# A table stage that also sorts keys: more table pieces ahead of each turn, keys shifted on chip, and their stores moved from SP's queue to POOL's

## The chip, the cores and the metric

The kernel runs on one core of one Trainium2 chip. The metric is the device time of one execution in microseconds (us), median of three runs. Five engines take part: PE (TensorE), DVE (VectorE), ACT (ScalarE), POOL (GpSimd) and SP (SyncE, which here only issues transfers).

## The reference

Four graph layers over 3125 nodes of 128 features and 100000 edges follow one another. The change lies in the preparation of the first:

```python
h = relu(layernorm(x))
proj = jnp.einsum('nd,rdo->nro', h, W_r)          # 32 relations: the table
k_base = (h @ Wk1)[src] + k_rel[edge_type] + Wk_b
scores = (jnp.sum(q * k_base, -1)[:, None] + q @ v_rule.T) * scale
attn = softmax of scores over equal (edge_type, dst)
out = segment_sum(proj[src, edge_type] * attn_mean[:, None], dst)
```

An edge needs `proj[src, edge_type]` and `h @ Wk1` of its source. The edges must also stand in the order of destination and type, so that the softmax over equal pairs becomes a scan.

## The kernel before

**The table.** `fuse_tables` writes a table to HBM that holds, for each node and each relation, the key part of the node and its projected row side by side. It is made in 200 pieces: 25 tiles of 128 nodes times 8 groups of 4 relations. One piece is two matmul instructions of PE (128x128 against 128x512 in float32, L581) into one of 3 PSUM banks, two copies of ACT (L596 and L597) into one of 6 slots in SBUF, and one store of 512 KB that SP issues (L612). PE waits before piece c until ACT has copied piece c - 3. ACT waits before piece c until the store of piece c - 6 has landed.

**The sort.** In the same block DVE sorts 131072 keys, one for each edge and padding, which lie in SBUF as 128 rows of 1024. It begins with 55 exchanges inside the rows. An exchange is one minimum and one maximum over 128x512 (L416, L417). Then come 14 moves. In each, PE turns the keys with eight transposes (L449), ACT copies one half out of PSUM (`copy_upper`, L456), and DVE does `top + 1` exchanges: `level + 1` of them after an even move, 10 after an odd one. There are seven levels of two moves. Ahead of every even move DVE also multiplies the keys by signs (L408). Two buffers, `type_keys` and `sort_keys`, take turns.

**The order on the engines.** PE, ACT and DVE each work strictly in program order. The list `done` says how many pieces are ahead of each turn in the programs of PE and of ACT. Ahead of turn 0 stand 50 pieces. Each level then puts `level + 1` pieces ahead of its odd turn (the two entries are both counted from the same start, the count at the even turn), and 11 ahead of the next even one. So `done` is 0, 50, 51, 62, 64, 75, 78, 89, 93, 104, 109, 120, 126, 137, 144, 200: 144 pieces stand ahead of the last turn, 56 behind it. ACT takes the pieces of a move first, then `copy_upper`.

**The key stores.** The sorted keys are needed in HBM twice: as they are, and shifted by one place (each key's predecessor in the whole order), because the next stage, `sorted_fields`, gathers rows of both with POOL (L640) and compares neighbours. SP issues these stores (`store_keys`, L556 to L562) ahead of the store of piece 148. First it waits until DVE has finished the sort. The shifted copy goes out as a store of 127 rows to an address that is one key further on, one of 1023 keys, and one of a single zero. The block ends when all pieces and all keys are stored; then every engine goes on to `sorted_fields`.

Of the kernel before, what the change touches and what calls it, by code (L numbers as in the profile page):

```python
# [29 lines left out]
P = 128  # L30
# [10 lines left out]
def ceil_div(a, b):  # L41
    return -(-a // b)
# [110 lines left out]
def wide(ap, at, n):  # L153

    u = ap.unsqueeze(at)
    shape = list(u.shape)
    shape[at] = n
    return u.to_broadcast(shape)
# [165 lines left out]
KEYS = 1024  # L324
# [4 lines left out]
MOVES = 14  # L329
# [202 lines left out]
def fuse_tables(net, hT, KN, fused):  # L532


    nc, NT, R = net.nc, net.NT, net.R
    WRf = net.WR[:, :, :].rearrange("p r o -> p (r o)")
    PER = R * D // 512
    ALL = NT * PER
    BANKS, SLOTS = 3, 6
    done = [0, 50]  # L540
    for level in range(7):
        done += [done[-1] + level + 1, done[-1] + level + 12]
    done = done[:MOVES + 1] + [ALL]
    with ExitStack() as sc:
        so = Sorter(net, sc, net.type_keys)
        so.place(sc)
        PO = net.sb(sc, "fused_rows", [P, SLOTS, 4, 2 * D])
        pP = net.ps(sc, "proj_ps", [P, BANKS, 512])
        net.loops += 1
        made, copied = net.loop_sem("proj_made"), net.loop_sem("proj_copied")  # L550
        stored = [net.loop_sem(f"proj_stored{k}") for k in range(SLOTS)]
        def store_keys(sp):

            sp.wait_ge(net.dve_done.sem, net.dve_done.after(1))
            last = net.sorted_types[1].rearrange("c q -> (c q)")
            sp.dma_start(net.sorted_types[0].rearrange("(p c) q -> p (c q)", p=P), so.now()  # L556
                         ).then_inc(net.stored.sem, 16)
            sp.dma_start(last[1:(P - 1) * KEYS + 1].rearrange("(p f) -> p f", p=P - 1), so.now()[0:P - 1, :]
                         ).then_inc(net.stored.sem, 16)
            sp.dma_start(last[(P - 1) * KEYS + 1:P * KEYS].rearrange("(p f) -> p f", p=1),  # L560
                         so.now()[P - 1:P, 0:KEYS - 1]).then_inc(net.stored.sem, 16)
            sp.dma_start(last[0:1].rearrange("(p f) -> p f", p=1), net.zero[0:1, 0:1]).then_inc(net.stored.sem, 16)  # L562

        rows_of = fused.rearrange("(u p j r) o -> u j p r o", p=P, r=4, j=PER)
        with nc.Block() as block:
            @block.vector
            def _(dve):
                link = net.dve.on(dve)
                so.signs(dve, link, net.step_i[:, 0:1])
                for part in so.vector(dve, link):  # L570
                    pass
                dve.sem_inc(net.dve_done.sem, 1)

            @block.tensor
            def _(pe):
                def project(move):
                    for c in range(done[move], done[move + 1]):
                        u, j = divmod(c, PER)
                        if c >= BANKS:
                            pe.wait_ge(copied.sem, copied.after(c - BANKS + 1))  # L580
                        pe.matmul(pP[:, c % BANKS, :], hT[:, u * P:(u + 1) * P], WRf[:, j * 512:(j + 1) * 512],  # L581
                                  start=True, stop=True).then_inc(made.sem, 1)

                for move in range(MOVES):
                    project(move)
                    so.turn_keys(pe, move)
                project(MOVES)

            @block.scalar
            def _(act):  # L590
                def take(move):
                    for c in range(done[move], done[move + 1]):
                        act.wait_ge(made.sem, made.after(c + 1))
                        if c >= SLOTS:
                            act.wait_ge(stored[c % SLOTS].sem, stored[c % SLOTS].after(16 * (c // SLOTS)))
                        act.copy(PO[:, c % SLOTS, :, 0:D], wide(KN[:, c // PER, :], 1, 4))  # L596
                        act.copy(PO[:, c % SLOTS, :, D:2 * D], pP[:, c % BANKS, :].rearrange("p (r o) -> p r o", o=D)  # L597
                                 ).then_inc(copied.sem, 1)

                for move in range(MOVES):  # L600
                    take(move)
                    so.copy_upper(act, move)
                take(MOVES)

            @block.sync
            def _(sp):
                for c in range(ALL):
                    u, j = divmod(c, PER)
                    if c == done[MOVES] + 4:
                        store_keys(sp)  # L610
                    sp.wait_ge(copied.sem, copied.after(c + 1))
                    sp.dma_start(rows_of[u, j], PO[:, c % SLOTS, :, :]).then_inc(stored[c % SLOTS].sem, 16)  # L612
                for k in range(SLOTS):
                    sp.wait_ge(stored[k].sem, stored[k].after(16 * ceil_div(ALL - k, SLOTS)))
                sp.wait_ge(net.stored.sem, net.stored.after(64))

    net.dve_done.passed(1)
    net.stored.passed(64)


def sorted_fields(net):
# [1726 lines left out]
def build(nc, a, out):  # L2348
    N, E, R = a["x"].shape[0], a["src"].shape[0], a["L0_gnn_W_r"].shape[0]
    with ExitStack() as ctx:  # L2350
# [39 lines left out]
        with ExitStack() as l0:  # L2390
# [18 lines left out]
            with ExitStack() as sc:  # L2409
                net.WR = net.sb(sc, "W_r", [P, R, D])  # L2410
                hT = net.sb(sc, "hT", [P, net.NP])
                KN = net.sb(sc, "node_tmp", [P, NT, D])
                with ExitStack() as sc2:
                    BX = net.sb(sc2, "BX", [P, R + net.NR])
                    rule_terms(net, a, BX)

                    inverse_root(net, net.st[:, 1, :], net.st[:, 0, :])
                    scale_relu(net, net.H[:, :, :], net.acc[:, :, 0:D], net.st)
                    turn_nodes(net, net.H, hT)
                    project(net, hT, net.WB[:, 0:2 * D], 2 * D, [  # L2420
                        (0, D, lambda t: net.QX[:, t, 0:D], net.vec["bq0"]),
                        (D, 2 * D, lambda t: KN[:, t, :], None)])
                    qT = net.H[:, :, :].rearrange("p t d -> p (t d)")
                    turn_nodes(net, net.QX[:, :, 0:D], qT)
                    project(net, qT, BX[:, :], R + net.NR, [
                        (0, R + net.NR, lambda t: net.QX[:, t, D:D + R + net.NR], None)])
                fuse_tables(net, hT, KN, fused)
# [232 lines left out]
```

## Time and profile before

| | |
|---|---|
| median of 3 runs | 5821.67 us (5816.56 to 5823.78) |
| the profiled execution, its own time | 5815.26 us |
| its span, first to last instruction | 5813.5 us |
| mean granted clock of TensorE, share of full | 0.734 |
| DVE busy | 4011.6 us, 69% |
| PE busy | 3326.5 us, 57% |
| POOL busy | 2476.7 us, 43% |
| ACT busy | 2062.6 us, 35% |
| moved by DMA | 955.07 MB, mean 164 GB/s |

The shares are averages over many stages. The block that the change touches runs from about 180 us to about 534 us, and no engine works on anything else in it. The profile's account of the chain that ended last reaches back only to the last DVE instruction, so this stage must be read from its own waits and from the timeline.

### The profile page before, as it was taken

How to read it: one execution, taken by the hardware profiler on the slowest of the kernel's cores; microseconds unless marked ns; L12 is line 12 of the kernel's file. 1: busy time of each engine (PE TensorE's matmuls, PEld its weight loads, DVE VectorE, ACT ScalarE, POOL GpSimd, SP SyncE). 2: the span in 40 equal slices, each digit the busy share in tenths (PEclk: the TensorE clock that was granted, in tenths of full speed). 3: DMA queues.
4: the chain of work that ended last, by engine and by line, in shares of the span. 5: the costliest groups of instructions: out<-in, count | busy, mean ns of one | idle time of the engine just before them, and what ended most of it. 6: DMA issues, size and time to landing. Idle time of an engine off the chain costs nothing. (4 is left out here: it accounts for less than half of the span.)

```text
span 5813.5 us, 81962 instructions
## 1 busy us (share of the span) xinstructions
PE 3326.5 (57%) x19951; PEld 2760.2 (47%) x19952; DVE 4011.6 (69%) x11835; ACT 2062.6 (35%) x4997; POOL 2476.7 (43%) x2468
## 2 busy tenths in 40 slices
PE   0774555555521872444578457666664466666663
PEld 0331445555421661333478346556654355565552
DVE  5771777777647777777421558877887567788786
ACT  0563444444420001222200025555554035555552
POOL 0000777777730000000000177777770377777760
PEclk9887566666765996777799657777786667777776
DMA  3575455555531652333457166666662366666661
GB/s 103 224 307 211 139 149 151 148 149 152 153 107 34 186 155 90 145 151 150 183 214 272 59 174 200 198 202 199 200 198 70 92 186 200 201 200 198 201 182 40
DMA packets 607805, 955.07 MB, mean 164 GB/s; under 512 B 66092, under 2 KB 403420, under 8 KB 589742
## 3 DMA queue, kind: packets, MB, share of 16 engines
q1 hardware_dynamic: 484614, 626.06, 32.0%
q0 software_dynamic: 117744, 321.81, 19.5%
q8 instruction: 175, 2.87, 0.2%
q10 hardware_dynamic: 5048, 2.49, 0.2%
q14 instruction: 224, 1.84, 0.1%
HBM read 576.77 MB, written 373.33 MB: 163 GB/s over the span
## 5 line engine op out<-in xcount | busy, mean ns | idle before, releaser
L1352 POOL DMA_INDIRECT k_rows<-kv_conv,src_i x1616 | 1626.4, 1006 | 2311.9 <-DVEq L1868 1820.0
L1352 POOL DMA_INDIRECT k_rows<-fused_table,pidx_i x808 | 817.3, 1012 | 283.4 <-issue 166.4
L1899 PE MATMUL pQX<-QX,onehotT 128*128 x3232 | 670.3, 371 | 438.4 <-DVE weight_terms L1765 337.8
L1899 PEld LDWEIGHTS pQX<-QX,onehotT 128*128 128x128 f32 x3232 | 581.4, 266 | 502.1 <-issue 500.9
L1914 PE MATMUL pA<-summands,onehot_sum 128*128 128x136 f32 x3040 | 612.7, 362 | 264.8 <-DVE more_sums L1801 242.7
L1524 PE MATMUL pQX<-QX,onehotT 128*128 x1616 | 452.7, 451 | 449.0 <-DVE rule_scores L1489 433.1
L1964 ACT ACTIVATE away<-iota,dloc 128x128 f32<-128x128 f32 x1616 | 516.0, 390 | 537.3 <-PE pA L1914 528.7
L1914 PEld LDWEIGHTS pA<-summands,onehot_sum 128*128 128x128 f32 x3040 | 534.7, 257 | 321.0 <-DVE summands L1809 167.8
L1764 DVE TENSOR_TENSOR products<-k_rows,pQX 128x512 f32<-128x512 f32 x404 | 275.3, 681 | 495.5 <-DMA k_rows<-kv_conv,src_i 492.0
L1524 PEld LDWEIGHTS pQX<-QX,onehotT 128*128 128x128 f32 x1616 | 377.1, 292 | 472.0 <-issue 472.0
L898 DVE TENSOR_SCALAR onehot_src<-iota_half,bucket_local 128x128 bf16<-128x128 bf16 x1408 | 347.4, 247 | 161.3 <-PE counts_ps L924 155.4
L1987 ACT CAST onehotT<-pT 128x512 f32<-128x512 bf16 x404 | 236.7, 586 | 552.1 <-PE pT L1891 550.4
L916 PE MATMUL counts_ps<-zero_half 128*128 128x512 bf16 x352 | 138.8, 538 | 403.6 <-issue 402.2
L899 DVE TENSOR_SCALAR onehot_dst<-iota_half,bucket_local 128x128 bf16<-128x128 bf16 x1408 | 347.0, 246 | 0.0
L937 ACT COPY counts<-counts_ps 128x512 f32<-128x512 f32 x352 | 180.7, 599 | 460.3 <-PE counts_ps L924 460.3
L988 PE MATMUL tile_sums<-H,pair_counts 128*128 128x128 f32 x2500 | 285.5, 278 | 60.9 <-DMA pair_counts<-pair_matrices 60.9
L1484 DVE TENSOR_TENSOR products<-k_rows,pQX 128x512 f32<-128x512 f32 x202 | 138.8, 687 | 255.7 <-DMA k_rows<-fused_table,pidx_i 243.9
L988 PEld LDWEIGHTS tile_sums<-H,pair_counts 128*128 128x128 f32 x2500 | 285.1, 195 | 61.4 <-DMA pair_counts<-pair_matrices 61.4
L1968 ACT ACTIVATE onehot_sum<-away,ones 128x512 f32<-128x512 f32 x404 | 291.7, 722 | 13.1
L1565 ACT CAST onehotT<-pT 128x512 f32<-128x512 bf16 x202 | 118.5, 587 | 475.6 <-PE pT L1515 475.3
L1755 DVE TENSOR_TENSOR onehot<-iota,dloc 128x512 bf16<-128x512 f32 x408 | 278.9, 684 | 1.2 <-PEq L1702 1.2
L1768 DVE TENSOR_REDUCE sums<-products 128x16 f32<-128x512 f32 x404 | 277.0, 686 | 0.0
(476 smaller groups left out, 6349.2 us busy)
## 6 DMA issues: line engine op xcount, KB each, us to landing
second_halves<-k_rows SPq DMA_DIRECT2D x606, 256.0 KB, 3.0
v_rows_back<-second_halves SPq DMA_DIRECT2D x404, 256.0 KB
fused_table<-fused_rows SPq DMA_DIRECT2D x200, 512.0 KB, 5.3
pair_matrices<-counts SPq DMA_DIRECT2D x88, 1024.0 KB, 3.8
pair_counts<-pair_matrices SPq DMA_DIRECT2D x50, 1600.0 KB, 6.2
rows<-second_halves SPq DMA_DIRECT2D x202, 256.0 KB, 2.8
k_rows<-kv_conv,src_i POOLq DMA_INDIRECT x1616
k_rows<-fused_table,pidx_i POOLq DMA_INDIRECT x808
```

The costliest lines, as they stand in the source:

```text
L898: dve.tensor_scalar(OHS[:, b, e, :], iota[:, :], local[:, 1, col], None, ALU.is_equal)
L899: ins = dve.tensor_scalar(OHD[:, b, e, :], iota[:, :], local[:, 0, col], None, ALU.is_equal)
L988: ins = pe.matmul(pS[:, t % 8, 0:D], A[:, t % RING, u, :], rows[:, u, :], start=u == 0, stop=u == NT - 1)
L1352: pool.indirect_dma_start(out=slots[:, g, e, :], out_offset=None, in_=table, in_offset=bass.IndirectOffsetOnAxis(ap=indices[:, k:k + 1], a ...
L1524: ins = pe.matmul(pQX[:, e, 0:D + XC], OT[:, b, e, :], net.QX[:, bass.ds(t, 1), 0:D + XC], start=True, stop=True)
L1755: dve.tensor_tensor(OH[:, (n - 1) % NG, :, :], wide(net.iota[:, :], 1, GS), wide(net.dloc[:, cols], 2, P), ALU.is_equal).then_inc(onehot_r ...
L1764: made = own(dve.tensor_tensor(PR[:, :, :], K[:, g, :, 0:D], pQX[:, :, 0:D], ALU.mult))
L1768: made = own(dve.tensor_reduce(R1[:, :, :], PR[:, :, :].rearrange("p e (h c) -> p e h c", h=H), AX, ALU.add))
L1899: ins = pe.matmul(pQX[:, e, 0:D + H], OT[:, (n - 1) % 2, e, :], net.QX[:, bass.ds(t, 1), 0:D + H], start=True, stop=True)
L1914: ins = pe.matmul(products_of(m, e), OS[:, b, e, :], M[:, b, e, :], start=True, stop=True)
L1964: ins = act.activation(away[:, e, :], net.iota[:, :], ACT.Abs, scale=-1.0, bias=net.dloc[:, col:col + 1])
L1968: act.activation(OS[:, b, :, :], away[:, :, :], ACT.Relu, scale=-1.0, bias=net.ones[:, 0:1]).then_inc(sum_onehot.sem, 1)
```

## The change

Two things change. The list `done` gets more pieces ahead of every turn: 60 ahead of turn 0, `level + 3` ahead of each odd turn and 13 ahead of each further even one. It becomes 0, 60, 63, 76, 80, 93, 98, 111, 117, 130, 137, 150, 158, 171, 180, 200: 180 pieces are ahead of the last turn, 20 behind it. And SP no longer stores keys. DVE copies the sorted keys one column on into the other buffer, POOL moves the last key of each row to the first column of the next row with a transfer inside SBUF, and POOL stores both buffers whole.

```diff
-    done = [0, 50]
+    done = [0, 60]
     for level in range(7):
-        done += [done[-1] + level + 1, done[-1] + level + 12]
+        done += [done[-1] + level + 3, done[-1] + level + 16]
...
-        def store_keys(sp):
-
-            sp.wait_ge(net.dve_done.sem, net.dve_done.after(1))
-            last = net.sorted_types[1].rearrange("c q -> (c q)")
-            sp.dma_start(net.sorted_types[0].rearrange("(p c) q -> p (c q)", p=P), so.now()
-                         ).then_inc(net.stored.sem, 16)
-            sp.dma_start(last[1:(P - 1) * KEYS + 1].rearrange("(p f) -> p f", p=P - 1), so.now()[0:P - 1, :]
-                         ).then_inc(net.stored.sem, 16)
-            sp.dma_start(last[(P - 1) * KEYS + 1:P * KEYS].rearrange("(p f) -> p f", p=1),
-                         so.now()[P - 1:P, 0:KEYS - 1]).then_inc(net.stored.sem, 16)
-            sp.dma_start(last[0:1].rearrange("(p f) -> p f", p=1), net.zero[0:1, 0:1]).then_inc(net.stored.sem, 16)
+        moved_on, keys_stored = net.loop_sem("keys_moved_on"), net.loop_sem("keys_stored")
+
+        def moved(so):
+
+            return so.A[1 - so.at]
...
-                dve.sem_inc(net.dve_done.sem, 1)
+                dve.memset(moved(so)[0:1, 0:1], 0.0)
+                dve.tensor_copy(moved(so)[:, 1:KEYS], so.now()[:, 0:KEYS - 1]).then_inc(net.dve_done.sem, 1)
+
+            @block.gpsimd
+            def _(pool):
+                pool.wait_ge(net.dve_done.sem, net.dve_done.after(1))
+                store = [so.now(), moved(so)[:, :]]
+                with nc.allow_non_contiguous_dma(reason="the last key of each row"):
+                    pool.dma_start(moved(so)[1:P, 0:1], so.now()[0:P - 1, KEYS - 1:KEYS]).then_inc(moved_on.sem, 16)
+                for k in range(2):
+                    if k == 1:
+                        pool.wait_ge(moved_on.sem, moved_on.after(16))
+                    pool.dma_start(net.sorted_types[k].rearrange("(p c) q -> p (c q)", p=P), store[k]
+                                   ).then_inc(keys_stored.sem, 16)
+                pool.wait_ge(keys_stored.sem, keys_stored.after(32))
...
-                    if c == done[MOVES] + 4:
-                        store_keys(sp)
...
-                sp.wait_ge(net.stored.sem, net.stored.after(64))
...
-    net.stored.passed(64)
```

## Rows read from the trace of the kernel before

**Rows 1.** Windows of the stage: length, busy us and (instructions), clock, DMA share, GB/s.
```profile
180.56:263.43 82.87, 55.61 (x100) 16.36 (x100) 78.68 (x122) 53.83 (x100) 0.00 (x0) 0.85 0.80 317
264.30:443.42 179.12, 130.81 (x326) 58.11 (x326) 140.21 (x202) 115.20 (x222) 0.00 (x0) 0.87 0.72 287
443.47:469.59 26.12, 0.00 (x0) 0.00 (x0) 0.00 (x0) 0.00 (x1) 0.00 (x0) 0.54 0.40 155
470.11:526.83 56.72, 49.20 (x86) 14.21 (x86) 0.00 (x0) 50.04 (x92) 0.00 (x0) 0.95 0.99 395
```

**Rows 2.** Waits between 130 and 680 us: total, times, longest.
```profile
PE keys_turned L449 <- DVEq L433: 69.3, 14, 22.7
...
ACT fused_rows L596 <- DMA fused_table<-fused_rows: 36.4, 38, 28.7
...
DVE type_keys L416 <- ACT sort_upper L456: 19.4, 8, 2.7
```

**Rows 3.** Timeline, start of the stage up to turn 0: start, us, engine.
```profile
182.67 0.62 ACT L596 COPY fused_rows<-node_tmp 128x512 f32<-128x512 f32 x1 [12.29 <-PE proj_ps L581]
...
184.38 0.62 ACT L596 COPY fused_rows<-node_tmp 128x512 f32<-128x512 f32 x1 [0.60 <-PE proj_ps L581]
...
243.64 0.58 ACT L597 COPY fused_rows<-proj_ps 128x512 f32<-128x512 f32 x1
...
264.30 1.97 PE L449 MATMUL keys_turned<-ident,sort_keys 128*128 128x128 f32 x8 [22.73 <-DVEq L433]
...
268.01 0.62 ACT L596 COPY fused_rows<-node_tmp 128x512 f32<-128x512 f32 x1 [1.12 <-PE proj_ps L581]
```

**Rows 4.** Timeline of level 0, and the odd turn of level 6.
```profile
268.45 1.10 PE L449 MATMUL keys_turned<-ident,type_keys 128*128 128x128 f32 x8 [0.48 <-DVEq L433]
...
270.20 0.69 DVE L416 TENSOR_TENSOR sort_keys<-keys_turned,sort_upper 128x512 f32<-128x512 f32 x1 [1.86 <-ACT sort_upper L456]
...
271.45 0.62 ACT L596 COPY fused_rows<-node_tmp 128x512 f32<-128x512 f32 x1
...
272.45 0.63 ACT L596 COPY fused_rows<-node_tmp 128x512 f32<-128x512 f32 x1
...
285.59 1.97 PE L449 MATMUL keys_turned<-ident,sort_keys 128*128 128x128 f32 x8 [5.27 <-DVEq L433]
...
291.22 1.10 PE L449 MATMUL keys_turned<-ident,sort_keys 128*128 128x128 f32 x8 [1.47 <-DVEq L433]
...
426.27 1.97 PE L449 MATMUL keys_turned<-ident,sort_keys 128*128 128x128 f32 x8 [3.44 <-DVEq L433]
```

**Rows 5.** Timeline, end of the sort and the stores of the keys.
```profile
442.69 0.69 DVE L417 TENSOR_TENSOR sort_keys<-type_keys 128x512 f32<-128x512 f32 x1
443.47 0.32 SPq L556 DMA_DIRECT2D sorted_type_keys<-sort_keys  x1
443.83 0.29 SPq L558 DMA_DIRECT2D sorted_type_keys<-sort_keys  x1
444.16 9.97 SPq L560 DMA_DIRECT2D sorted_type_keys<-sort_keys  x1
...
454.50 73.33 SPq L612 DMA_DIRECT2D fused_table<-fused_rows  x52
469.59 0.62 ACT L596 COPY fused_rows<-node_tmp 128x512 f32<-128x512 f32 x1 [28.74 <-DMA fused_table<-fused_rows]
```

**Rows 6.** DMA rate between 443 and 470 us, in 40 equal slices.
```profile
GB/s 0 49 407 322 18 12 18 12 24 18 24 24 30 24 24 30 24 24 273 376 382 388 395 382 152 340 316 218 394 376 376 261 115 24 30 24 24 24 24 30
```

**Rows 7.** Timeline of the tail and the start of the next stage.
```profile
481.95 0.62 ACT L596 COPY fused_rows<-node_tmp 128x512 f32<-128x512 f32 x1 [0.17 <-DMA fused_table<-fused_rows]
...
519.39 0.62 ACT L596 COPY fused_rows<-node_tmp 128x512 f32<-128x512 f32 x1 [0.15 <-DMA fused_table<-fused_rows]
...
526.25 0.58 ACT L597 COPY fused_rows<-proj_ps 128x512 f32<-128x512 f32 x1
533.87 0.07 DVE L649 MEMSET pidx_i<- 128x8 int32 x1 [90.48 <-PEq L565]
```

## The prediction

> **What bounds the stage now.** I read the windows of the stage first, then its waits, then its timeline. The stage has four parts [rows 1]. Up to 263.4 us DVE is busy 78.7 of 82.9 us: it does the exchanges inside the rows while the first 50 pieces are made. Up to 443.4 us DVE is busy 140.2 of 179.1 us and DMA moves 287 GB/s. Then come 26 us in which no engine works, and a tail of 57 us in which DVE has nothing left and DMA runs at 395 GB/s with a share of 0.99. So two chains lie one after the other that could lie side by side: the sort on DVE, and the stores of 200 pieces. The sort waits only for its own turns; its idle time ahead of the first exchange of a move is at most 2.7 us, and PE stands ready 14 times before DVE asks, 69.3 us in all [rows 2]. The pieces wait for the end of the sort twice over: 56 of them stand behind the last turn, and SP, which stores them, stands still until the sorted keys exist. ACT's longest wait for a store slot is 28.7 us [rows 2], and it is the hole behind the sort [rows 5]. The next stage starts when the last piece has landed, at 533.87 us [rows 7], so a microsecond taken from the last piece is taken from the kernel.
>
> **The prices that the sum uses.** A piece costs 1.25 us where the stores set the pace (from 481.95 to 519.39 us are 30 pieces, 1.248 us each [rows 7]), 1.00 us where ACT sets it and slots are free (271.45 to 272.45 [rows 4]), and 1.71 us where PE runs at its lower level, 1.2 GHz (182.67 to 184.38 [rows 3]). A turn's transposes take 1.10 us at the full 2.4 GHz and 1.97 us at the lower level: every turn of even number before was slow, having found PE idle for 3.4 us or more; turns 1 and 3 found it idle for 0.5 and 1.5 us and were fast [rows 3, 4]. From an odd turn to the next even one are 17.14 us (268.45 to 285.59); from an even one to the next odd one 4.15 us at level 0 and 5.63 at level 1 [rows 3, 4], so 4.15 + 1.46 x level. A level is 21.3 + 1.46 x level us, and seven make 180, the length of the second part [rows 1].
>
> **The first 60 pieces.** The 50th is copied at 244.2 us, turn 0 asked for at 264.3 [rows 3]. Ten more at 1.25 us end at 256.7 us. They fill an idle gap of PE and ACT and cost nothing; the cover left is 7.6 us.
>
> **More pieces inside the levels.** A level gets L + 16 pieces instead of L + 12, L being its number. Their stores need 20 + 1.25 L us of the level's 21.3 + 1.46 L: they fit, with 1 to 3 us to spare. In detail:
> - 13 pieces between an odd turn and the next even one. ACT takes the first some 2.0 us after the turn, then 13 at 1.0 to 1.25 us end 15.0 to 18.3 us after it. The next half-copy of ACT could start at 17.14 + 2.0 (slow transposes, as at 264.30) = 19.1 us. No delay; cover 0.8 us at the worst.
> - L + 3 pieces between an even turn and the next odd one. After a slow turn ACT gets the first piece 3.7 us on (264.30 to 268.01 [rows 3]); it is 1.2 us of copies and the other L + 2 follow at 1.0 to 1.25, then the half-copy of 0.6. DVE can go on 7.5 + L us (slots free) to 8.0 + 1.25 L us (slots full) after the even turn. Before it went on after 5.9 + 1.46 L (264.30 to 270.20 [rows 3, 4]). The delay is 1.6 - 0.46 L or 2.1 - 0.21 L us; summed over the seven levels, where it is positive, 4 or 10 us.
> - The other way, PE is idle some 2 to 3 us less ahead of the even turns. If that keeps its clock at 2.4 GHz, each turn gives 0.87 us back and the delay of the first piece shrinks with it: 6 us gained in all, not lost.
> I take +4 us: the ends are -6 and +10, and rows at 1.00 us a piece are the rule right after a turn. The last turn moves from 426.3 to 430.3 us, the end of the sort from 443.4 to 447.4.
>
> **The tail.** Behind the last turn stand 20 pieces instead of 56. ACT starts them 3.7 us after it, at 434.0; 20 at 1.25 us would end at 459.0, the first half dozen at 1.0 us takes 1.5 off: 457.5. SP's wait is gone, and with it the hole of 26.1 us. From ACT's last copy (end 526.8) to the next stage's first instruction (533.9) are 7.0 us [rows 7], which stay.
>
> **The keys.** DVE adds a memset and a copy of 128x1023. A float32 pass over half as many columns takes 0.69 us [rows 5]; I take 1.1 us, with 0.7 and 1.4 as ends. On POOL three transfers are issued; POOL does nothing else in the stage [rows 1], so nobody is queued behind its waits, and only the end of the block waits for it. What they cost is not in the trace. Bounds: below, the 0.3 us of SP's simple issue; above, the whole 26 us from SP's first key store to ACT's next copy [rows 5]. In that hole two things are seen. SP needs 9.97 us to issue one store of 1023 keys, and for some 9 us the rate is only 12 to 30 GB/s, about a sixteenth of the 400 GB/s before [rows 6]: the 127-row store runs on one of 16 engines, and the six pieces issued at 454.5 us wait for that one. The two stores now are 128 whole rows, the kind of L556, which the slices show passing at 407 and 322 GB/s in two of them [rows 6], so I price them like pieces, 1.25 us each when they share the engines: 2.5 us on top of the tail, 460.0 us. The first key transfer is 127 single keys; at 1 to 10 us for it, the second store is issued at 450 to 459 us. It should land a few us later, under the last pieces, whose last store is only issued at 460.
>
> The Trainium skill has the one-engine case: "DMA: Bandwidth & Descriptors", section "Why a DMA increments its semaphore by 16 and not by 1", says that the number of engines must divide the slowest dimension, so 127 rows go to one. The trace agrees: 12 to 30 GB/s is the rate of one engine. The page makes an exception of GpSimd's direct copies, which it says can be spread with 8 rows to an engine; no row here shows that, and the sum holds either way, since the 127 keys are 508 bytes.
>
> **The sum.** The next stage starts at 460.0 + 7.0 = 467.0 instead of 533.9: 67 us less. Cross-check: 36 pieces x 1.25 = 45, plus the hole of 26, minus the 4 of the sort, is 67. Against the profiled execution's own 5815.3 us that is 5748; the median of the runs stands 6.4 us above it, so I forecast 5821.7 - 67 = **5755 us**. No later instruction changes.
>
> **The rivals.**
> - **The pieces stretch the sort.** PE and ACT work in order, and the start-up behind each turn may not be hidden by the six slots. If it never were, a level would be (L + 16) x 1.25 + 3.7 + 2.0 + 1.2 = 26.9 + 1.25 L us, 5.6 - 0.2 L more than before, 35 us over seven. It speaks against it that during a start-up full slots keep DMA busy. Half of it would be 18 us, 14 more than I took: 5769 us.
> - **The keys arrive last.** If the shift by single keys and the second store take the 26 us that the old stores took, the stage ends at 447.4 + 1.1 + 26, and about 3 us on the next one starts: 478, 56 us saved, 5766 us. If both whole stores also ran on one engine (512 KB at 25 GB/s are 20 us each), about 490 + 3 (41 us saved): 5781 us. It speaks against this that L556 ran wide.
> - **The clock of TensorE falls and stays low (the other side).** At 1.2 GHz a piece costs 1.71 us, and a level (L + 16) x 1.71 + 3.9 = 31.3 + 1.71 L: 10.0 + 0.25 L more than before, 75 us over seven levels instead of my 4; the tail costs 20 x 0.46 = 9 more. That turns 67 saved into 13 lost: 5835 us. It decides once some six of seven levels run so. Against it: with PE fed at the pace of the stores, the granted clock is 0.95 in the tail [rows 1], and the change fills PE's idle gaps.
> - **No gain.** The next stages could give it back only through a wait that spans them; all engines idle until 533.87, POOL's and DVE's included, so I see no such wait. It would be 5822 us.
>
> The Trainium skill ("DMA: Bandwidth & Descriptors", section "Rules for kernel authors") says that issuing from GpSimd adds no bandwidth, since all queues share 16 engines. Here that would take nothing back, as it is SP's order and not bandwidth that is relieved; no run so far shows it.
>
> **Chances and range.** Forecast 0.70, stretched sort 0.14, late keys 0.09, slow clock 0.03, no gain 0.04. A measurement of this kernel tells 0.2%, 12 us, from no change. Faster than that 0.93, within it 0.04, slower 0.03. The forecast's own range is 5743 (the clock kept up in the turns and the slots free) to 5763 (the 10 us end). With the spread of the runs of some 4 us below, and the stretched sort and the late keys above, 8 in 10 lie in 5738 to 5781.
>
> **What the profile after would show.** SP issues stores from 184 us on with no wait for DVE. The wait of 28.7 us of ACT is gone. Turn 0 still at 264.3 us; turn 13 near 430; fewer slow turns if the clock holds. DMA share near 0.95 from 190 to 460 us. ACT's last copy near 460, POOL's second store landed before 466, the first instruction of the next stage near 467. The prediction is wrong if DVE's waits for ACT's half-copy ahead of `type_keys`, 19.4 us now [rows 2], grow to 30 or more, if POOL's last store lands after the last piece, or if the stages behind are not just shifted.

## The result and the profile after

The changed kernel takes 5755.8 us in the median (5745.3 to 5763.1, 4 runs) against 5821.1 us; the ratio is 0.9886, 95% interval 0.9874 to 0.9899. Run again in a later comparison it took 5759.4 us, ratio 0.9884 (0.9869 to 0.9899). The forecast was 5755 us.

The windows of the stage in the profile of the changed kernel, with the same columns as [rows 1] (start and end, length, busy us and instructions of PE, PE's weight loads, DVE, ACT and POOL, then TensorE's granted clock, DMA share and GB/s): the first pieces up to the last exchange ahead of turn 0, the moves of the sort, and the part from POOL's first key transfer to the next stage.
```profile
181.51:264.36 82.85, 66.79 (x120) 19.25 (x120) 78.68 (x123) 64.82 (x120) 0.00 (x0) 0.93 0.96 380
265.22:446.72 181.50, 154.96 (x384) 64.88 (x384) 140.21 (x202) 145.62 (x282) 0.00 (x0) 0.91 0.94 373
447.75:465.12 17.37, 3.86 (x8) 0.89 (x6) 0.00 (x0) 6.11 (x12) 1.74 (x3) 0.75 0.93 366
```
DVE's busy time in the moves is what it was, 140.2 us; beside it DMA now moves 373 GB/s instead of 287. The sort is 2.4 us longer (181.5 against 179.1). The hole of 26 us is gone, and so is most of the tail.

The timeline of the changed kernel, from the last turn to the next stage, answers to [rows 5, 7]:
```profile
430.48 1.10 PE L449 MATMUL keys_turned<-ident,sort_keys 128*128 128x128 f32 x8 [1.49 <-DVEq L433]
...
446.77 0.69 DVE L567 COPY type_keys<-sort_keys 128x1023 f32<-128x1023 f32 x1
...
447.75 0.59 POOL L574 DMA_DIRECT2D type_keys<-sort_keys  x1 [321.78 <-DVEq L559]
448.33 0.61 POOL L578 DMA_DIRECT2D sorted_type_keys<-sort_keys  x1
...
451.89 0.54 POOL L578 DMA_DIRECT2D sorted_type_keys<-type_keys  x1 [2.94 <-DMA type_keys<-sort_keys]
...
455.45 0.62 ACT L604 COPY fused_rows<-node_tmp 128x512 f32<-128x512 f32 x1 [1.58 <-DMA fused_table<-fused_rows]
455.97 0.58 ACT L605 COPY fused_rows<-proj_ps 128x512 f32<-128x512 f32 x1
465.12 0.07 DVE L653 MEMSET pidx_i<- 128x8 int32 x1 [17.67 <-PEq L559]
```
And its waits between 130 and 680 us, which answer to [rows 2]:
```profile
PE keys_turned L449 <- DVEq L433: 35.7, 11, 10.0
...
DVE type_keys L416 <- ACT sort_upper L456: 21.0, 8, 3.2
...
DVE sort_keys L416 <- ACT sort_upper L456: 14.0, 6, 3.2
ACT fused_rows L604 <- DMA fused_table<-fused_rows: 11.8, 43, 1.6
```
PE waits half as long for the turns as before (35.7 us against 69.3), DVE hardly longer for ACT, and ACT's longest wait for a slot fell from 28.7 to 1.6 us. That is the change in these rows: idle time of PE and ACT was filled, and the wait behind the sort is gone.

Three more rows of the changed kernel matter: its key transfers between 440 and 470 us, and the last piece, the only one that SP issues from 456.4 us on (KB each, us from issue to landing):
```profile
sorted_type_keys<-type_keys POOLq DMA_DIRECT2D x1, 512.0 KB, 8.1
...
type_keys<-sort_keys POOLq DMA_DIRECT2D x1, 0.5 KB, 3.9
```
```profile
fused_table<-fused_rows SPq DMA_DIRECT2D x1, 512.0 KB, 7.6
```
The second key copy is issued at 451.9 and lands 8.1 us later, at 460.0. SP issues its last piece at 456.6, and it lands 7.6 us later, at 464.2. The keys are not last, and the next stage starts 0.9 us after that piece.

### The profile page after: what moved, and what is told of

Same layout as the page of the kernel before. It is cut to its first block and busy times, and to the rows that moved or that the text cites. A ratio compares the mean times of both kernels' runs of the same rounds, so it can differ in the third digit from the quotient of the medians.

```text
span 5754.6 us, 81933 instructions
## 1 busy us (share of the span) xinstructions
PE 3297.5 (57%) x19921; PEld 2749.0 (48%) x19952; DVE 4012.6 (70%) x11837; ACT 2059.1 (36%) x4997; POOL 2483.0 (43%) x2471
## 5 line engine op out<-in xcount | busy, mean ns | idle before, releaser
L1528 PE MATMUL pQX<-QX,onehotT 128*128 x1616 | 447.8, 448 | 464.2 <-DVE rule_scores L1493 449.6
```

The costliest lines, as they stand in the source:

```text
L1528: ins = pe.matmul(pQX[:, e, 0:D + XC], OT[:, b, e, :], net.QX[:, bass.ds(t, 1), 0:D + XC], start=True, stop=True)
```

## The experiments

All times of stages below count from SP's first store of a piece to the first instruction of the next stage, because that first store itself comes anywhere from 182.7 to 186.3 us in these profiles. Before: 350.1 us (183.80 to 533.87); changed: 280.4 (184.73 to 465.12). Each ratio is taken against runs of the kernel before in the same comparison; their medians lay between 5820.7 and 5825.7 us, so medians of different comparisons differ a little for that alone.

| kernel | ahead of last turn | keys stored by | stage, us | median, us | ratio (95% interval) |
|---|---|---|---|---|---|
| before | 144 | SP, old form | 350.1 | 5821.1 | 1 |
| before, again | 144 | SP, old form | 350.7 | 5818.1 | 0.9999 (0.9990 to 1.0009) |
| changed | 180 | POOL, new form | 280.4 | 5755.8 | 0.9886 (0.9874 to 0.9899) |
| changed, again | 180 | POOL, new form | 280.6 | 5759.4 | 0.9884 (0.9869 to 0.9899) |
| pieces only | 180 | SP, old form | 309.6 | 5777.5 | 0.9923 (0.9906 to 0.9939) |
| stores only | 144 | POOL, new form | 325.1 | 5799.4 | 0.9962 (0.9948 to 0.9976) |
| SP stores, new form | 180 | SP, new form | 290.8 | 5763.2 | 0.9900 (0.9883 to 0.9916) |
| POOL stores, old form | 180 | POOL, old form | 281.7 | 5752.2 | 0.9885 (0.9868 to 0.9903) |
| old counts in the levels | 154 | POOL, new form | 313.5 | 5788.0 | 0.9934 (0.9921 to 0.9948) |
| 66 ahead of turn 0 | 186 | POOL, new form | 270.9 | 5746.1 | 0.9867 (0.9852 to 0.9882) |
| 193 pieces | 193 | POOL, new form | 269.2 | 5741.4 | 0.9857 (0.9842 to 0.9872) |
| 193 pieces, again | 193 | POOL, new form | 271.5 | 5748.3 | 0.9875 (0.9859 to 0.9892) |
| 193 pieces, old form | 193 | POOL, old form | 273.4 | 5743.5 | 0.9863 (0.9846 to 0.9879) |
| all 200 | 200 | POOL, new form | 281.3 | 5748.9 | 0.9874 (0.9857 to 0.9890) |

### The two halves of the change

The kernel before with the new counts alone:
```diff
-    done = [0, 50]
+    done = [0, 60]
     for level in range(7):
-        done += [done[-1] + level + 1, done[-1] + level + 12]
+        done += [done[-1] + level + 3, done[-1] + level + 16]
```


> The new piece counts (180 ahead of the last turn), with SP still storing the keys in the old form ahead of piece 184. Theory (two independent gains: 36 pieces moved under the sort, and the hole behind the sort removed): the hole of 26 us stays, from about 446 to 472 us; then 10 pieces at 1.25 us and 7 us to the next stage, which starts near 491 us, 42 us earlier than in the kernel before: 5779 us. Rival (the counts give everything, since the hole would be hidden by the stores still in flight): next stage near 467 us, 5756 us. Rival (the stretched sort): the sort ends past 455 us and the total is above 5785 us.

It took 5777.5 us. The hole stays where the theory has it: the sort ends at 447.1 us, and ACT's next copy starts at 473.2. SP's queue in its timeline:
```profile
447.50 0.29 SPq L558 DMA_DIRECT2D sorted_type_keys<-sort_keys  x1
447.83 9.34 SPq L560 DMA_DIRECT2D sorted_type_keys<-sort_keys  x1
```
The stage is 40.5 us shorter than before (expected 42). The other half alone is the changed kernel with the old two lines of `done`:

> The new key stores (DVE copy, POOL transfers), with the old piece counts (144 ahead of the last turn, 56 behind). Theory: the hole goes, the 56 pieces run on at 1.25 us, the two whole-row stores add 2.5 us: ACT's last copy ends near 503 us and the next stage starts near 510 us, 24 us earlier than before: 5797 us. Together with the pieces alone this gives the whole change. Rival (the stores are the whole gain): 5756 us. Rival (they give nothing, since 56 pieces bound by the stores follow anyway): 5821 us.

It took 5799.4 us, and its stage is 25.0 us shorter (expected 24). The halves add up to 65.5 us of the change's 69.7. Of the 4.2 us that are missing, 2.3 are the sort, which takes 183.8 us in the profile of the pieces alone and 181.5 in that of the changed kernel; the other 1.9 stay open. The rivals that gave everything to one half, or nothing to the stores, fall, and so does the stretched sort, which should have ended past 455 us.

### What made the hole: the queue or the form

Here SP issues the new form, ahead of piece 184 (the same number of pieces behind the last turn as it was ahead of piece 148 before):
```diff
+        def store_keys(sp):
+            sp.wait_ge(net.dve_done.sem, net.dve_done.after(1))
+            store = [so.now(), moved(so)[:, :]]
+            sp.dma_start(moved(so)[1:P, 0:1], so.now()[0:P - 1, KEYS - 1:KEYS]).then_inc(moved_on.sem, 16)
+            for k in range(2):
+                if k == 1:
+                    sp.wait_ge(moved_on.sem, moved_on.after(16))
+                sp.dma_start(net.sorted_types[k].rearrange("(p c) q -> p (c q)", p=P), store[k]
+                             ).then_inc(keys_stored.sem, 16)
...
+                    if c == done[MOVES] + 4:
+                        store_keys(sp)
```


> As the changed kernel, but the three key transfers in their new form are issued by SP ahead of piece 184, where SP waits for the end of the sort. It tells the wait in SP's queue from the form of the stores. Theory: both count. SP stands still from about 436 to 448 us and then some 4 us for the shift inside SBUF; the slots free up near 458 us, 10 pieces follow, and the next stage starts near 477 us, 12 us after the changed kernel: 5767 us. Rival (only the queue order counts): as with the old form there, near 491 us, 5780 us. Rival (only the form counts): 465 us, 5756 us.

The timeline shows the wait that remains, ACT's for a slot:
```profile
450.73 6.28 SPq L620 DMA_DIRECT2D fused_table<-fused_rows  x6
454.45 0.62 ACT L604 COPY fused_rows<-node_tmp 128x512 f32<-128x512 f32 x1 [11.40 <-DMA fused_table<-fused_rows]
```
The stage takes 290.8 us: 10.4 more than the changed kernel, 18.8 less than with the old form in the same place. So as long as SP issues the stores, both count, and the form is the greater part: 18.8 us of 29.2. The old stores on SP cost more than the wait for the sort.

Then the old form from POOL's queue, the other diagonal:
```diff
-                dve.memset(moved(so)[0:1, 0:1], 0.0)
-                dve.tensor_copy(moved(so)[:, 1:KEYS], so.now()[:, 0:KEYS - 1]).then_inc(net.dve_done.sem, 1)
+                dve.sem_inc(net.dve_done.sem, 1)
...
+                pool.dma_start(net.sorted_types[0].rearrange("(p c) q -> p (c q)", p=P), so.now()
+                               ).then_inc(keys_stored.sem, 16)
+                pool.dma_start(last[1:(P - 1) * KEYS + 1].rearrange("(p f) -> p f", p=P - 1), so.now()[0:P - 1, :]
+                               ).then_inc(keys_stored.sem, 16)
+                pool.dma_start(last[(P - 1) * KEYS + 1:P * KEYS].rearrange("(p f) -> p f", p=1),
+                               so.now()[P - 1:P, 0:KEYS - 1]).then_inc(keys_stored.sem, 16)
```


> As the changed kernel, but POOL issues the four key stores of the kernel before (127 rows to a shifted address, 1023 keys, one zero); DVE's copy and the shift inside SBUF are left out. Theory A (the 127-row store goes to one of 16 engines from POOL's queue too, as it did from SP's): that engine carries 508 KB more at about 25 GB/s, 20 us, beside its share of the pieces; the pieces wait for it and the next stage starts near 485 to 495 us, 5776 to 5786 us. Theory B (from POOL's queue it is spread over 16 engines): the DMA rate stays near 400 GB/s, the next stage starts near 466 us, 5757 us; the 1023 keys of the last row may keep POOL busy for up to 10 us, which is hidden by the pieces.

Theory B holds. Three of POOL's four issues, and the DMA rate in 40 slices of 443 to 470 us, to be read beside [rows 5, 6]:
```profile
446.25 0.58 POOL L574 DMA_DIRECT2D sorted_type_keys<-sort_keys  x1
446.80 0.53 POOL L576 DMA_DIRECT2D sorted_type_keys<-sort_keys  x1
447.30 0.52 POOL L578 DMA_DIRECT2D sorted_type_keys<-zero  x1
```
```profile
GB/s 394 413 407 413 394 419 388 395 358 388 401 225 170 297 340 335 337 402 407 431 425 401 419 394 419 437 401 401 413 279 61 0 0 0 24 97 0 97 0 97
```
The stretch at 12 to 30 GB/s is gone (until the pieces are done, the lowest slice is 170), with the same 127 rows and the same shifted address. The 1023 keys that held SP for 9.97 us are issued by POOL in 0.53. The stage takes 281.7 us, 1.3 more than the changed kernel. The move to POOL's queue alone, with the old form, thus gives 27.9 of the 29.2 us (309.6 to 281.7), and the new form adds 1.3 to it, while the new form alone gave 18.8: the two parts do not add up, and either order is a fair way to tell them. The shift on chip is not needed once POOL stores and pieces are still in flight. The Trainium skill ("DMA: Bandwidth & Descriptors", section "Why a DMA increments its semaphore by 16 and not by 1") has both facts, the rule that sends 127 rows to one engine and an exception, measured on trn2, for some direct copies that GpSimd issues. The kernel before (12 to 30 GB/s from SP) agrees with the rule and this run (170 GB/s or more from POOL, beside the pieces) with the exception.

### What a piece is worth, and how many fit

The changed kernel with the old counts in the levels (`level + 1`, `level + 12`), but 60 ahead of turn 0:

> 60 pieces ahead of turn 0, but the old counts in the levels: 154 ahead of the last turn, 46 behind it. It prices the pieces in the levels alone. Theory: a piece moved from the tail under the sort is worth 1.25 us; 26 pieces fewer than in the changed kernel cost 32 us, of which 2.4 come back because the sort is not stretched: next stage near 495 us, 5786 us. Rival (the ten pieces ahead of turn 0 are the ones that count, since in the levels PE and ACT are busy anyway): next stage below 475 us.

The stage takes 313.5 us, 33.1 more for 26 pieces: 1.27 us each. The rival, which had the next stage start below 475 us, falls: it starts at 497.0. Then more pieces than the change has. First `done = [0, 66]`:

> 66 pieces ahead of turn 0 instead of 60 (14 behind the last turn). In the changed kernel the stores run dry only once, from about 263 to 269 us, ahead of and during turn 0. Theory (the stage is now bound by the stores): filling that gap moves the last piece up by 5 to 7 us, the sort by no more than 1; the end of the stage is then set together by the second key store, near 459 us. The next stage starts at 459 to 461 instead of 465.1 us: 5751 us, a difference that only the profile can show. Rival (the sort sets the end already): no change, 465 us.

The stage is 9.5 us shorter, not 4 to 6. Turn 0 now takes 1.09 instead of 1.97 us, with PE idle for 2.3 us before it and not for 10.0, and the sort is 2.1 us shorter (179.4 against 181.5). ACT's last copy ends at 446.7 us and POOL's second key store lands at 456.0, so here the keys are last: 10.9 us pass from the end of the sort to the next stage. The medians of this kernel and of the changed one, 5746.1 and 5759.4 us, point the same way, but their intervals overlap. Next, one piece more in each level as well:
```diff
-    done = [0, 60]
+    done = [0, 66]
     for level in range(7):
-        done += [done[-1] + level + 3, done[-1] + level + 16]
+        done += [done[-1] + level + 4, done[-1] + level + 17]
```
That puts 193 pieces ahead of the last turn and 7 behind it; the 187 and 13 in the expectation are a slip.

> 66 pieces ahead of turn 0 and one more in each level (level + 4, then 13): 193 - 6 = 187 pieces ahead of the last turn, 13 behind it in the list that is cut at turn 13. Theory: DMA is already at its full rate for nearly all of the sort, so more pieces ahead of the odd turns can only hold the turns back: each odd turn 0.5 to 1.3 us later, the sort ends 5 us later, at 452 us; the tail is 7 pieces shorter than in the changed kernel, and the keys now arrive last, near 464 us; next stage 466 to 470 us, 5757 to 5761 us. Rival (there is still room): the sort ends at 447 and the next stage starts at 459.

The theory was wrong. The rival had the direction, but the next stage starts at 452.0 us, not at 459. The window of the moves:
```profile
263.39:444.84 181.45, 149.87 (x380) 58.97 (x380) 140.30 (x202) 150.35 (x286) 0.00 (x0) 0.95 1.01 401
```
The sort takes 181.45 us, as in the changed kernel, beside DMA at a share of 1.01 and 401 GB/s. Faster turns pay for the added pieces: 12 of the 14 take less than 1.5 us, against 9 in the changed kernel. The stage ends 7.2 us after the sort, with no piece left:
```profile
444.89 0.69 DVE L567 COPY type_keys<-sort_keys 128x1023 f32<-128x1023 f32 x1
...
447.82 0.54 POOL L578 DMA_DIRECT2D sorted_type_keys<-type_keys  x1 [0.76 <-DMA type_keys<-sort_keys]
...
452.02 0.07 DVE L653 MEMSET pidx_i<- 128x8 int32 x1 [6.45 <-PEq L559]
```
Once more with other executions:

> The kernel with 193 pieces ahead of the last turn once more. In its first profile 12 of the 14 turns ran at the full clock and the sort ended at 444.8 us; the kernel with the same counts and POOL's old form had four slow turns and two half-fast ones and ended at 449.0. Theory (with these counts the stores, PE and the sort are so evenly matched that the end of the sort depends on which turns find PE at its lower clock): it lies between 444 and 450 us here, and the next stage starts 7.2 us after it, at 452 to 457; 5741 to 5746 us, again faster than the changed kernel by 0.2 to 0.3%. Rival (the counts themselves fix it at 444.8): within 0.5 us of that.

```profile
447.82 0.69 DVE L567 COPY type_keys<-sort_keys 128x1023 f32<-128x1023 f32 x1
```
The sort ended at 447.78 us, the next stage started at 454.96, and the median was 5748.3 us, above the 5741 to 5746 expected. The theory on the sort holds: its end varies by 3 us between these two, its length by 2.3 (183.7 against 181.45), and the 14 turns together take 18.8 us against 16.5, 2.2 more. So the counts alone do not fix the end of the sort. The stage is 9 to 11 us shorter than the changed kernel's. All eight executions of this kernel (5739.6 to 5749.5 us) lie below the four of the changed kernel's second comparison (5750.4 to 5761.5), though not below all of its first (5745.3 to 5763.1). That 193 pieces beat 186 is not shown: the stages take 269.2 and 271.5 us against 270.9. The sort is 2.0 to 4.3 us longer, and the end behind it 3.7 us shorter (7.2 against 10.9).

One piece more again (`level + 5`, `level + 18`), so that all 200 are ahead of the last turn:

> One piece more in each level than in the kernel with 193: 66 ahead of turn 0, 18 + level in each level, so all 200 pieces stand ahead of the last turn. It looks for the point where the pieces stretch the sort. Theory (the stores are the limit at 1.26 us each, counted from 183 us): the last turn cannot come before 183 + 200 x 1.26 = 435 us instead of 428.6 to 430, the sort ends near 450 to 452 us and the next stage starts near 457 to 459, 5 to 7 us later than with 193 pieces: 5747 us. Rival (the six slots absorb it): the sort ends at 445 us and the next stage starts at 452, as with 193.

This is the stretched sort. DVE's two waits in its profile:
```profile
DVE type_keys L416 <- ACT sort_upper L456: 26.0, 8, 5.2
DVE sort_keys L416 <- ACT sort_upper L456: 21.0, 6, 4.7
```
Together they are 47.0 us against 34.8 and 37.1 in the two profiles with 193, and the sort takes 193.6 us (263.42 to 457.01), 12.1 and 9.9 more. The stage is longer than theirs by the same 12.1 and 9.9 us, not by 5 to 7. ACT's last copy ends at 442.0 us, so the table is long finished while the sort goes on. The theory had the direction; it took only the pace of the stores into account and not the order on ACT, which takes every piece of a move before it copies the half that DVE waits for.

Last, the old form from POOL with 193 pieces (in this profile three turns took 1.97 us and two 1.55 and 1.81; the expectation quoted above counts four slow ones):

> The two best parts together: 66 pieces ahead of turn 0 and 17 + level in each level (193 ahead of the last turn, 7 behind), and POOL storing the keys in the old form, without DVE's copy and without the shift inside SBUF. With the pieces gone, the end of the stage in the kernel with 193 pieces was set by the sort (keys ready 445.6 us, POOL's second store landed near 451, next stage 452.0). Theory (the keys are the last link, and each of their steps counts): leaving out the copy (0.7 us) and the wait for the shift (1.4 us) brings the next stage 2 us forward, to about 450 us, 5739 us in all. Rival (the 127-row store is slower than a whole-row one once no pieces cover it): 455 us or later.

The 2 us did not come, and the rival's slower store is there, though 4.1 us of the 456.6 are the sort's later end (448.96 us against 444.84). From the end of the sort (448.96 us) to the next stage (456.63) are 7.7 us, against 7.2 with the copy and the shift. The sort is the longest of the three with 193 pieces, 185.2 us. The rate in 40 slices of 440 to 470 us shows why the end is no shorter:
```profile
GB/s 404 415 399 404 421 393 399 431 393 317 0 0 0 0 404 317 218 235 224 0 0 0 0 33 0 87 0 87 71 16 87 0 87 87 0 87 0 87 76 11
```
The whole-row store runs at 404 GB/s, the shifted one behind it at about 225. What leaving out the copy and the shift saves, the slower store takes. Whether its shifted address or the two small stores issued with it slow it down was not separated.

### The later stages

> The changed kernel once more, for the spread of its stages between executions. In the first profile the next stage starts 68.8 us earlier than in the kernel before, but the span is only 58.9 us shorter; 4.7 us of the difference are in the first gather stage and 2.9 in the last one. Theory (executions differ by that much): with this profile the two gather stages are as long as before within 5 us, with either sign. Rival (the change makes the gathers slower): both are again longer by 3 to 5 us.

> The kernel before, once more, for the length of its later stages. In its first profile the first gather stage took 1062.3 us from its first to its last gather issue; in all eight profiles of changed kernels it took 1065.5 to 1070.0. Theory (spread of executions, the first profile was a short one): 1065 to 1070 us here too, a ratio of 1 within its interval. Rival (an earlier start of the stage makes its gathers slower): 1062 us again.

The gathers of the first stage took 1069.8 us (520.7 to 1590.5) in the changed kernel's second profile, 7.5 us more than in the first profile of the kernel before: outside the 5 us of the theory, and with the sign of the rival. They took 1065.1 us (589.5 to 1654.6) in the second profile of the kernel before, so its first profile, 1062.3, was a short one, as the second theory had it. Over everything behind the table stage (start of the next stage to the end of the span) the kernel before has 5279.6 and 5281.3 us, the twelve other profiles 5281.3 to 5290.5. The two of before are at the low end. The medians of whole executions do not show such a loss: over the twelve comparisons with changed kernels, what the median gained on the kernel before differs from what the stage gained by 5.2 us less to 5.7 more, 0.4 more on average. That speaks for the spread of executions against a cost of the earlier start; it is not proof.

## Why the prediction was right

- **The two chains.** Right. Each half of the change gives its own part of the 69.7 us, 40.5 and 25.0, and they add up but for 4.2 us, as the cross-check had it: 36 pieces at 1.25 us, and the hole.
- **The first 60 pieces at nothing.** Right. Turn 0 came 0.9 us later in the profile, as the whole stage did. There was more cover than the change uses: 66 pieces fit, with a sort of 179.4 us.
- **The levels at +4 us.** They cost 2.4. From even to odd turns the delays are 1.0 us at levels 0 and 1 and about nothing above, 1.7 in all; expected were 1.6 falling by 0.46 a level. From odd to even turns I had no delay, with 0.8 us of cover; six of them add 1.6 us. The last stretch gave 0.9 back, because turn 13 found the full clock.
- **The clock.** The sentence that every even turn before was slow is wrong: turn 12 took 1.37 us, and turn 13, an odd one, 1.97. Nor do 3.4 us of idle PE ahead of a turn make it slow: turn 12 found PE idle for 4.38 us, and turn 4 of the changed kernel, after 4.20 us, took 1.09. The seven slow turns before became four at 1.97 us and two between in the changed kernel; the granted clock of the moves rose from 0.87 to 0.91. It is no steady gain of 6 us, but the rival in which the clock stays low found no support: it rose further, to 0.95, in the first profile with 193 pieces.
- **The tail.** Predicted were 29.7 us from the last turn to the end of ACT's last copy; it took 26.1. The turn was fast, so ACT had its first piece after 2.0 us and not 3.7, and ACT ran at 1.00 us a piece for 12 pieces instead of six. From the last copy to the next stage were 8.6 us and not 7.0, as the last piece took 7.6 us to land; that part of the keys' 2.5 us fell behind the last copy is the likely reason, and no run separates it. Next stage at 465.1, forecast 467.0.
- **The keys.** Right in place and nearly in size: DVE's copy took 0.69 us and not 1.1, the shift landed 3.9 us after its issue, inside the 1 to 10, and the second store at 460.0. The row for one engine was read rightly, and moving the store to POOL would have removed it without the new form.
- **The signs of being wrong.** DVE's waits ahead of `type_keys` are 21.0 us, not 30, and POOL's last store lands at 460.0, ahead of the last piece at 464.2. The stages behind took 9.9 us more in the first profile (5289.5 against 5279.6), so the third sign did show there; the medians above speak for the spread of executions.
- **The sum.** 67 us forecast; 65.3 in the medians, 68.8 in the start of the next stage. Part of the closeness is luck. Sizes cancel: up to the last turn the levels cost 3.3 us and not 4, the tail was 3.6 us better, the end 1.6 worse and the whole stage 0.9 late. And the changed kernel's four executions spread over 18 us, so that their median met the forecast within 1 us says little of itself.

## What to carry to other kernels

A queue that issues stores in order should not hold a wait for another chain: an engine that is free in that stage, here POOL, costs 0.6 us an issue and lets the others go on. Where two chains share engines that work in order, count the pieces that fit under each step of the slower chain, and stop where the stores are at their full rate: here 186 of 200 ahead of the last turn cost the sort nothing (179.4 us against 179.1 before), 193 cost it 2 to 6 us and left the stage about as short, and all 200 made the sort 193.6 us and the stage 8 to 12 us longer than with 193. When a store runs at about a sixteenth of the rate of its neighbours, look at its row count and at the queue that issues it before changing the data.

## What the hardware showed that I had not expected

The same store of 127 rows ran at 12 to 30 GB/s when SP issued it [rows 6] and at about 225 GB/s when POOL did, and one of 1023 keys in a single row took 9.97 us to issue on SP and 0.53 us on POOL. From POOL too it had little more than half the rate of the store of 128 whole rows ahead of it, 404 GB/s; the cause stays open. In the changed kernel, beside the pieces, POOL's two stores of 512 KB landed 6.8 and 8.1 us after their issue; with 193 pieces ahead and none left in flight, each took 3.0 us.
